# Fusing a state space layer's exit with the next layer's projection into one pipeline over tiles

### Which function is being tuned?

```python
y = y * rsqrt(mean(y*y, -1) + 1e-05) * rms_w        # end of _mamba2, 32 channels a group
ym = y @ W_out
ym = ym + skip_scale * xs
ym = _layernorm(ym, ln_w, ln_b)
x  = x + (ym @ proj_w + proj_b)                     # exit of the state space layer
t  = _ln_t(x)                                       # start of the second attention
h  = (t @ W_gat).reshape(M, HEADS, NUM_EXPERTS)
a_src = (h * att_src).sum(-1)
a_dst = (h * att_dst).sum(-1)                       # later read per edge, by its node
```

### What was edited?

`mamba_out` takes over the work of `heads` for the second layer, and the call of `heads` is dropped there; the first layer still uses it. Per tile, the second norm (hn) reads x straight from the buffer of the result in SBUF. PE's list has eight stages, ACT's nine, DVE's eight. The two norms have a mean bank each and share one bank for the variance: nm's variance of tile i also waits for hn's Ln of tile i-3, and hn's variance of tile i for nm's Ln of tile i+2. The two parities of the table rows share one bank, too. SP issues all loads and stores of x, in a list written out without a loop; POOL has only the scatters, and ACT issues the stores of xn and of the table as `heads` did. The constants of the second part are loaded and prepared ahead of the tiles. The core of the diff, where "..." marks what is left out:

```diff
 class Norm:
-    def __init__(self, nc, room, name, mean_w, eps, source, arrived, dest, dest_free):
+    def __init__(self, nc, room, name, mean_w, eps, source, arrived, dest, dest_free, var=None, var_free=None):
-        self.var=room.pb(name+"_var",[P,T])
+        self.var=room.pb(name+"_var",[P,T]) if var is None else var
+        self.var_free=var_free
...
         self.logged.before(pe,i,1)
+        if self.var_free: self.var_free(pe,i)
...
 def mamba_out(...)
+        vP=r.pb("vP",[P,T])
+        hp=r.pb("hp",[P,2,4,HW])
+        def rows_free(dve,i,par):
+            stored(dve,xn_stored,i,par)
+            rows.before(dve,i,2)
-        nm=Norm(...,lambda i,par:nn[:,par,:],lambda e,i,par: projected.before(e,i,2))
+        nm=Norm(...,lambda i,par:nn[:,par,:],lambda e,i,par: projected.before(e,i,2),
+                vP[:,:],lambda e,i: hn.logged.of(e,i-3))
+        hn=Norm(nc,r,"hn",mw[:,:],eps[:,0:1],lambda i,par:xo[:,par,:],lambda e,i,par: added.of(e,i),lambda i,par:xn[:,par,:],rows_free,
+                vP[:,:],lambda e,i: nm.logged.of(e,min(i+2,TILES-1) if isinstance(i,int) else i+2))
...
         def _(sp):
+            def load_x(i):
+                added.before(sp,i,2)
+                sp.dma_start(xt[:,i%2,:],x[:,i*T:(i+1)*T]).then_inc(x_in[i%2],16)
+            def store(i):
+                added.of(sp,i)
+                sp.dma_start(x_out[:,i*T:(i+1)*T],xo[:,i%2,:]).then_inc(x_out_in[i%2],16)
+            for k in range(TILES+5):
+                if k<TILES: load(k)
+                if 0<=k-3<TILES: load_x(k-3)
+                if k>=5: store(k-5)
...
         def _(pe):
+            def table_rows(i,par):
+                hn.normed.of(pe,i)
+                copied.before(pe,i,2)
+                for q in range(4):
+                    last=nc.tensor.matmul(hp[:,par,q,:],xn[:,par,q*P:(q+1)*P],w[:,:],start=True,stop=True,skip_group_check=True)
+                last.then_inc(rows.sem,1)
-            lagged(pe,TILES,[mean_square,mix,lambda i,p:nm.pe_mean(pe,i,p),lambda i,p:nm.pe_var(pe,i,p),project],last_first=True)
+            lagged(pe,TILES,[mean_square,mix,lambda i,p:nm.pe_mean(pe,i,p),lambda i,p:nm.pe_var(pe,i,p),project,lambda i,p:hn.pe_mean(pe,i,p),lambda i,p:hn.pe_var(pe,i,p),table_rows],last_first=True)
...
         def _(act):
+            def leave(i,par):
+                rows.of(act,i)
+                stored(act,t_stored,i,par)
+                sent_done.before(act,i,2)
+                nc.scalar.copy(hs[:,par,:,:],hp[:,par,:,:]).then_inc(copied.sem,1)
+                nc.scalar.dma_start(xn_out[:,bass.ds(i*T,T)],xn[:,par,:]).then_inc(xn_stored[par],16)
+                copied.of(act,i)
+                nc.scalar.dma_start(table[bass.ds(i*T,T),:].rearrange("(q p) f -> p q f",p=P),hs[:,par,:,:]).then_inc(t_stored[par],16)
-            lagged(act,TILES,[square,root,lambda i,p:None,lambda i,p:nm.act_square(act,i,p),lambda i,p:nm.act_root(act,i,p)],last_first=True)
+            lagged(act,TILES,[square,root,lambda i,p:None,lambda i,p:nm.act_square(act,i,p),lambda i,p:nm.act_root(act,i,p),lambda i,p:None,
+                              lambda i,p:hn.act_square(act,i,p),lambda i,p:hn.act_root(act,i,p),leave],last_first=True)
...
         def _(dve):
             def add_x(i,par):
...
+                hn.centred.before(dve,i,2)
-            lagged(dve,TILES,[scale,add_skip,lambda i,p:nm.dve_centre(dve,i,p),norm,add_x],last_first=True)
+            lagged(dve,TILES,[scale,add_skip,lambda i,p:nm.dve_centre(dve,i,p),norm,add_x,lambda i,p:hn.dve_centre(dve,i,p),lambda i,p:hn.dve_scale(dve,i,p),lambda i,p:None],last_first=True)
         def _(pool):
-            def load(i,par):
...
+            for i in range(TILES):
+                copied.of(pool,i)
+                pool.sem_inc(send_gate,1)
+                for q in range(4):
+                    k=i*4+q
+                    pool.indirect_dma_start(ad,bass.IndirectOffsetOnAxis(ap=keep.start_row[:,k:k+1],axis=0),hs[:,i%2,q,20:24],None).then_inc(sent[i%2],16)
+                if i: landed_rows(i-1)
+            landed_rows(TILES-1)
...
-        project(1,x3)
```

More of the change, by code:

```diff
@@ L2040, with mamba_out @@
 PADT=TOK+2
-def mamba_out(nc, y, xs, x, wo, rms, skip, lnw, lnb, pw, pb, same_mean, ones, x_out, tag="m3"):
+def mamba_out(nc, y, xs, x, wo, rms, skip, lnw, lnb, pw, pb, same_mean, ones, x_out, wg, att, xn_out, table, keep, ad, tag="m3"):
     with ExitStack() as ctx:
@@ L2054, in mamba_out @@
         xo=r.sb("xo",[P,2,T])
+        xn=r.sb("xn",[P,2,T])
+        hs=r.sb("hs",[P,2,4,HW])
         wos=r.sb("wo",[P,2,P])
@@ L2063, in mamba_out @@
         mw=r.sb("mw",[P,P])
+        w=r.sb("w",[P,HW])
+        at=r.sb("att",[P,32])
+        prod=r.sb("prod",[P,2,16])
         eps=r.sb("eps",[P,1])
@@ L2067, in mamba_out @@
         qP=r.pb("qP",[P,T])
+        vP=r.pb("vP",[P,T])
+        hp=r.pb("hp",[P,2,4,HW])
         w_in=r.sem("w_in")
+        w_prod=r.sem("w_prod")
         ready=r.sem("ready")
@@ L2072, in mamba_out, with stored @@
         x_in=r.pair("x_in")
-        out=Stores(r,"out")
-        squared,meaned,logged,rooted,scaled,mixed,skipped,affine,projected,added=r.flags("squared meaned logged rooted scaled mixed skipped affine projected added")
-        nm=Norm(nc,r,"n",mw[:,:],eps[:,0:1],lambda i,par:ym[:,par,:],lambda e,i,par: skipped.of(e,i),lambda i,par:nn[:,par,:],lambda e,i,par: projected.before(e,i,2))
+        x_out_in,xn_stored,t_stored=r.pair("x_out"),r.pair("xn_out"),r.pair("t_out")
+        def stored(eng,sems,i,par):
+            if not (isinstance(i,int) and i<2): eng.wait_ge(sems[par],(i-par)*8)
+        sent=r.pair("sent")
+        send_gate=r.sem("send_gate")
+        squared,meaned,logged,rooted,scaled,mixed,skipped,affine,projected,added,rows,copied,sent_done=r.flags("squared meaned logged rooted scaled mixed skipped affine projected added rows copied sent_done")
+        def rows_free(dve,i,par):
+            stored(dve,xn_stored,i,par)
+            rows.before(dve,i,2)
+        nm=Norm(nc,r,"n",mw[:,:],eps[:,0:1],lambda i,par:ym[:,par,:],lambda e,i,par: skipped.of(e,i),lambda i,par:nn[:,par,:],lambda e,i,par: projected.before(e,i,2),
+                vP[:,:],lambda e,i: hn.logged.of(e,i-3))
+        hn=Norm(nc,r,"hn",mw[:,:],eps[:,0:1],lambda i,par:xo[:,par,:],lambda e,i,par: added.of(e,i),lambda i,par:xn[:,par,:],rows_free,
+                vP[:,:],lambda e,i: nm.logged.of(e,min(i+2,TILES-1) if isinstance(i,int) else i+2))
         block=ctx.enter_context(nc.Block())
@@ L2078, in _, with load @@
         def _(sp):
[L2079 to L2088, removed]
+            for d,v in ((wos[:,:,:],wo),(rm[:,:],rms),(sk[:,:],skip.partition_broadcast(P)),(lw[:,:],lnw),(lb[:,:],lnb),(pws[:,:],pw),(pbs[:,:],pb),(sm[:,:],same_mean),(mw[:,:],ones),
+                        (w[:,0:16],wg),(at[:,:],att.partition_broadcast(P))):
+                sp.dma_start(d,v).then_inc(w_in,16)
+            def load(i):
+                scaled.before(sp,i,2)
+                sp.dma_start(yt[:,i%2,:,:],y.rearrange("q p n -> p q n")[:,:,i*T:(i+1)*T]).then_inc(y_in[i%2],16)
+                skipped.before(sp,i,2)
+                at_=i//TPI*PADT+i%TPI*T+2
+                sp.dma_start(xst[:,i%2,:],xs[:,at_:at_+T]).then_inc(s_in[i%2],16)
+            def load_x(i):
[8 more added lines that the diff above has]
+                if k>=5: store(k-5)
+            for sems in (x_out_in,xn_stored,t_stored):
+                for v in sems: sp.wait_ge(v,TILES//2*16)
         @block.tensor
@@ L2091, in _ @@
             nm.pe_start(pe)
-            for f in (meaned,mixed,projected): f.start(pe)
-            pe.wait_ge(w_in,16*9)
-            pe.wait_ge(ready,1)
+            hn.pe_start(pe)
+            for f in (meaned,mixed,projected,rows): f.start(pe)
+            pe.wait_ge(w_in,16*11)
+            pe.wait_ge(ready,3)
             def mean_square(i,par):
@@ L2115, in _ @@
             nm.act_start(act)
-            for f in (squared,logged,rooted): f.start(act)
-            act.wait_ge(ready,1)
+            hn.act_start(act)
+            for f in (squared,logged,rooted,copied): f.start(act)
+            act.wait_ge(ready,3)
             def square(i,par):
@@ L2134, in _ @@
             nm.dve_start(dve)
+            hn.dve_start(dve)
             for f in (scaled,skipped,affine,added): f.start(dve)
-            dve.wait_ge(w_in,16*9)
+            dve.wait_ge(w_in,16*11)
             nc.vector.memset(eps[:,:],1e-5)
+            for k in range(2):
+                nc.vector.tensor_tensor(prod[:,k,:],w[:,0:16],at[:,16*k:16*k+16],ALU.mult).then_inc(w_prod,1)
+            dve.wait_ge(w_prod,2)
+            for k in range(2):
+                nc.vector.tensor_reduce(w[:,16+4*k:20+4*k],prod[:,k,:].rearrange("p (h e) -> p h e",e=4),AX.X,ALU.add).then_inc(ready,1)
             for q in range(2):
@@ L2156, in add_x, with landed_rows @@
                 landed(dve,x_in,i,par)
-                out.done.before(dve,i,2)
+                stored(dve,x_out_in,i,par)
```

(14 more changed lines are left out.)

### What does the profiler show before the change?

The page is one execution under the profiler, slowest core; times in us unless marked ns, Lnnn a source line. Parts: engine busy times, 40 slices in busy tenths (PEclk is TensorE's granted clock), DMA queues, the critical chain, the costliest instruction groups (busy, mean ns, idle before and its releaser), DMA issues. The chain is left out here.

```text
span 17979.5 us, 237539 instructions
## 1 busy us (share of the span) xinstructions
PE 7273.0 (40%) x86506; PEld 3911.3 (22%) x86506; DVE 7920.9 (44%) x12617; ACT 4027.1 (22%) x6749; POOL 9760.8 (54%) x10003
## 2 busy tenths in 40 slices
PE   0179701422112221125799999873222112221114
PEld 0123301211111111012255555331111011111112
DVE  9978589511111111147588888641111111111128
ACT  0123201211000111003665656551111001111000
POOL 0012588777777777771110101147777777777764
PEclk9589855666556666567899999986666566665556
DMA  1011211422222222235211111343222222222226
GB/s 47 0 51 43 78 37 15 104 65 61 57 54 58 61 61 59 53 102 181 69 49 47 49 47 49 122 132 70 61 61 61 54 58 57 61 61 57 54 57 220
DMA packets 949418, 1207.43 MB, mean 67 GB/s; under 512 B 371956, under 2 KB 587092, under 8 KB 929236
## 3 DMA queue, kind: packets, MB, share of 16 engines
q1 hardware_dynamic: 394036, 571.90, 9.8%
q10 hardware_dynamic: 225888, 444.68, 7.3%
q0 software_dynamic: 328768, 179.97, 7.3%
HBM read 672.45 MB, written 523.25 MB: 67 GB/s over the span
## 5 line engine op out<-in xcount | busy, mean ns | idle before, releaser
L963 POOL DMA_INDIRECT g_got<-table,g_ring x8192 | 8040.0, 981 | 2518.7 <-issue 2489.1
L1160 DVE TENSOR_TENSOR g_z<-g_gs,g_adm 128x512 f32<-128x512 f32 x64 | 44.0, 688 | 6003.3 <-DMA g_gs<-rows 6003.3
L1004 PE MATMUL g_ffn<-g_xn,g_w 128*128 128x512 f32 x1024 | 559.8, 691 | 3962.7 <-ACT g_hid L1018 3936.6
L1004 PE MATMUL g0s_turn<-g_xn,g_w 128*128 128x512 f32 x1024 | 557.3, 688 | 3309.5 <-ACT g0s_ei L1018 3308.3
L1116 ACT ACTIVATE g_low<-g_z 128x512 f32<-128x512 f32 x64 | 38.5, 601 | 6722.5 <-DVE g_z L1160 6710.6
L529 POOL DMA_INDIRECT m2b_got<-dst,k_blki x256 | 243.6, 951 | 2174.7 <-DVE m2b_le L541 2114.1
L1004 PEld LDWEIGHTS g_ffn<-g_xn,g_w 128*128 128x128 f32 x1024 | 191.9, 216 | 4284.5 <-ACT g_hid L1018 4189.7
L1004 PEld LDWEIGHTS g0s_turn<-g_xn,g_w 128*128 128x128 f32 x1024 | 190.4, 215 | 3630.2 <-ACT g0s_ei L1018 3561.0
L1295 POOL DMA_INDIRECT g_tot<-state,k_last_row x512 | 579.0, 1131 | 156.1 <-issue 156.1
L529 POOL DMA_INDIRECT cb_got<-dst,k_blki x256 | 251.0, 981 | 725.0 <-DVE cb_le L541 661.9
L909 POOL DMA_INDIRECT ad<-h_hs,k_start_row x512 | 502.7, 982 | 240.6 <-issue 150.6
(11 more groups left out here) (437 smaller groups left out, 18327.7 us busy)
## 6 DMA issues: line engine op xcount, KB each, us to landing
g_got<-table,g_ring POOLq DMA_INDIRECT x8192
ffn<-g_y ACTq DMA_DIRECT2D x128, 1024.0 KB, 4.8
g_yin<-ffn SPq DMA_DIRECT2D x128, 1024.0 KB, 7.5
rows<-g_got SPq DMA_DIRECT2D x512, 192.0 KB, 1.9
g_gs<-rows ACTq DMA_DIRECT2D x64, 1536.0 KB, 6.3
state<-g_out ACTq DMA_DIRECT2D x64, 1536.0 KB, 5.4
h_x<-x SPq DMA_DIRECT2D x128, 256.0 KB
xn<-h_xn ACTq DMA_DIRECT2D x128, 256.0 KB
```

The source lines that it names most:

```text
L963: pool.indirect_dma_start(self.got[:,par,k,:],None,self.table,bass.IndirectOffsetOnAxis(ap=self.ring[:,par,k:k+1].bitcast(u32),axis=0)).th ...
L1004: TE.matmul(self.hP[:,f,:],self.w1[:,e,f*P:f*P+P],self.xs[:,par,:],start=True,stop=True).then_inc(self.up,1)
L1160: V.tensor_tensor(z[:,:,:],gs[:,par,:,16:20],adm[:,:,:],ALU.add).then_inc(shaped.sem,1)
```

### What were the times without the change?

| what | value |
|---|---|
| median of 3 runs | 17989.77 us |
| the profiled execution's own time | 17981.01 us |
| its span, first to last instruction | 17979.5 us |
| mean granted TensorE clock over the span | 0.704 |
| PE, DVE, ACT, POOL busy over the span | 40%, 44%, 22%, 54% |
| HBM read, written | 672.45 MB, 523.25 MB |

### What was predicted before the run?

The prediction took ACT's in-order chain through DVE as the bound, 11.4 us a tile; start 60, 56 tiles 638, end 63 and 1.3 ahead sum to 762 against 863.8, a gain of 101: 17889 us, range 17840 to 17965.

### Did it help?

Change in run time: -0.5%.

| | before | after |
|---|---|---|
| median of 7 runs | 17983.3 us (17969.37 to 18017.68) | 17895.7 us (17872.07 to 17922.04) |
| profiled execution: own time, span | 17981.0, 17979.5 | 17886.6, 17885.0 |
| first square to the next block's first issue | 863.8 us | 774.4 us |
| HBM read | 672.45 MB | 655.61 MB |

The ratio of the times is 0.995 with a 95% interval of 0.9939 to 0.996: faster by 0.5%, 88 us by the medians. The forecast was 17889, 101 us less than the median of the three runs that it had. The 16.8 MB that are no longer read are the second load of x (32768 × 128 values of 4 bytes).

A forecast was written before the change was run, and what follows sets the result against it.

The forecast's parts named there:

- two detours through DVE: Per tile, nm's and hn's squares on ACT each wait for DVE's centring behind its scale; idle about 2.0 and 1.6 us.
- the rival with a partial loss of clock: PE's first three matmuls behind its pause run slower, making the bank's loop 12.2 us a tile; 17934 us, chance 0.18.
- 56 full tiles, 11.4 each: 638: Steady part of the merged block: ACT's chain, old part 7.09, new part 4.21, plus 0.1 us not shown.
- Start: 60: Filling the pipeline: 26.7 us to nm's first Ln, then two steps of 7.5, one of 8, one of 10.5.
- End: 63: Draining: steps of 10.4, 8.1, 8.1, three of 5.5, last tile 6.3, scatters 5.3, exit 4.5; plus 4 for low clock.
- Two more loads and small products: 1.3: Two more weight loads and the constants' small products ahead of the first square, estimated at 1.3 us.
- PE's pause of 2.7 us: PE idles some 2.7 us each tile ahead of nm's variance, waiting for hn's Ln to free the shared bank.
- The issue on ACT, 0.42 with its gap to the next operation: ACT's issue of the table's DMA, 0.39 us plus 0.03 to the next operation, counted in each tile's period.
- the rival that called issue and copy hidden: Table's issue and copy on ACT cost nothing, period 10.8 us; 34 us more gain, 17855 us, chance 0.12.
- The bank's round trips on the path: Rival: shared variance bank makes the norms run one behind the other, 12.8 us a tile; 17967, no change, chance 0.10.
- Slower, PE at the low level: Rival: PE at low clock from nm's variance to mean square, loop 14.8 us, 190 us more; 18079, chance 0.10.
- POOL and SP at nothing: POOL's scatters, 5.26 us a tile, and SP's x and y queue lie hidden under the 11.4 us period.

The follow-up runs named there:

- 5: act_order: changed kernel with ACT's order in a round changed, hn's Ln and Exp ahead of copy and issues, hn's square after nm's Exp; 9.51 us a tile, ratio 0.9875.
- 1: warm: changed kernel plus one constant 512-column matmul on PE right ahead of nm's variance, result overwritten; 11.34 us a tile, block 752.5 us.
- 2: own_bank: changed kernel with both mean-square halves in one bank, the freed bank going to nm's variance so no norm shares; 11.34 us a tile, block 752.5 us.
- 3: half_mix: changed kernel with the second half's matmul of the mixing projection left out; 11.92 us a tile at clock 0.86, block 781.4 us.
- experiment 4: sp_table: changed kernel with the issue of the table's DMA moved from ACT's queue to SP's; 10.48 us a tile, ratio to before 0.9918.
- 6: order_sp: changed kernel with both ACT's new order (5) and the table's DMA issue moved to SP; 9.51 us a tile, 17766.9 us.
- 8: dve_order: on top of ACT's new order (5), DVE centres nm's tile ahead of the previous tile's scale and affine; 9.51 us a tile, ratio to before 0.9882.
- no_scatter: Changed kernel with the scatter of a_dst left out, POOL only passing on the buffer's flag; 11.72 us a tile, block 767.7 us.

### Why was the prediction right?

**The mechanism held in the main.** ACT's chain with its two detours through DVE sets the period, PE waits for hn's Ln ahead of nm's variance, the scatters come in bursts with POOL idle between them, and the clock stays above 0.9. Its bound was shown by taking it away: ACT's order alone (5) took 2.2 us off a tile, 1.8 of it beyond the clock's 0.39. But a sign that the prediction named for being wrong came too: ACT waits for PE ahead of the Ln pair (L2127 before, L2168 now) on 22 of 51 tiles. The forecast and the rival with a partial loss of clock hold side by side, tile by tile.

**The sum, term by term.** The forecast's 762 us from the first square on came out as 774.4, 12 more. That it came so close is in part luck, since the end's 9 less take back half of the tiles' 19 more.
- *56 full tiles, 11.4 each: 638.* Measured 657.0. This is the term that was mis-sized. The chain itself was right: with the clock at full, tiles alternate between 11.25 and 11.42 us, 11.34 in the mean (1, 2). Its two halves, on the second tile above: nm's Ln to the copy 6.99 (11656.87 to 11663.86) against the forecast's 7.09, and copy to nm's Ln 4.35 (11652.52 to 11656.87) against 4.21 and 0.1. On top came the clock, 0.39 us a tile or 22 us in 56, which the forecast had put into a rival.
- *Start: 60.* Measured 63.8: 25.9 up to nm's first Ln, then steps of 7.4, 9.0, 10.2 and 11.3, the last three longer than the forecast's 7.5, 8 and 10.5.
- *End: 63.* Measured 53.6. From the last nm's Ln to the last hn's Ln it took 11.3, and not three steps of 5.5, and the 4 added for PE at the low clock did not come on top, though the granted clock of the last 28 us was 0.72.
- *Two more loads and small products: 1.3.* They lie ahead of the first square, outside the 774.4; the distance from the last L1858 of the block before (L1856 there) to the first square grew from 46.0 to 47.9.

The block's gain is 89.4 us, the span's 94.5, the medians' 88. That the three agree is luck as well: outside the block the two profiled executions differ by +11.5 us ahead of the 2.4 ms block, −15.0 in it, +1.9 between the two and −3.5 behind.

**PE's pause of 2.7 us.** It was 2.4 to 2.6 behind a tile at full clock and 1.6 to 1.7 behind a slow one. The rival that gave 12.2 a tile was right on the slow tiles (12.40, some 11.99), and its remark that a slower PE pauses less is why it was wrong on the others. On a slow tile PE lost 1.7 us from nm's variance to the end of the mean square (6.92 us on the first tile above, 5.22 on the second), where the rival had 2.0. Experiments 1 to 3 show pause and clock as cause and effect from both sides. Why 7 of the 29 long pauses cost nothing stays open.

**The issue on ACT, 0.42 with its gap to the next operation.** It was of the right kind: the rival that called issue and copy hidden fell with experiment 4, which gave 0.86 us, the issue with its 0.37 of waiting for the copy. The Trainium skill (DMA: Bandwidth & Descriptors, on issuing engines not being separate DMA queues) calls the sequencer's time usually small relative to the DMA. Here the issue is 0.45 us, and experiments 4 and 6 show that with its wait it costs 0.86 or nothing, according to whether it stands in the cycle.

**The bank's round trips on the path.** Not so in this order (2), but they became the bound as soon as ACT's detours were covered (8). The forecast's sum for this loop was about right: 10.2 us, 0.79 of it copy and issue, which ACT's new order takes out of the loop; that leaves 9.4, and 9.51 was measured.

**Slower, PE at the low level.** It did not come, at a pause of 3.44 us either (3). The Trainium skill (TensorE: Matmul & The Clock Gate, A second HAM failure mode) tells of a clock that swings where PE idles for short stretches while it cycles through banks. That is borne out in its kind: the clock swung behind the pauses at the shared bank, and it stood at 1.00 without the sharing (2), but also with it once a matmul stood in the pause (1). In size it was 0.39 us a tile here, not the 3.4 of that rival.

**POOL and SP at nothing.** Held: no_scatter gives 11.72, and in the middle stretch no engine that computes waits for y, xs, x or a store.

### What carries over to other kernels?

Add up the cycles of a pipeline, and not the busy time of its engines: each cycle goes in order through engines and buffers, and only the longest counts. An edit outside it gives nothing (order_sp, dve_order), and the second longest says how much an edit in it can give. An in-order engine that starts a step and waits for its answer is best given another tile's work in between. And a gain of half a per cent is judged in the block's own trace, since an untouched block can differ by nearly as much from one execution to the next.

### What did the runs show of the hardware?

- The granted clock can alternate from tile to tile. Behind a PE pause of 2.57 us two passes took 1.71 us and the next four 2.93; behind 1.67 us 1.02 and 1.88; behind 3.44 us 2.05 for the first two. Of the 29 pauses of 2.4 to 2.6 us in the middle stretch 22 were followed by slow passes, of the 22 of 1.6 to 1.7 none. The kernels whose longest pause was 1.5 to 1.7 us on every tile (warm, own_bank, sp_table) stood at 1.00.
- So more work on PE made the block 22 us shorter (warm), and less work made it 7 us longer (half_mix).
- An issue that waits for the operation just ahead of it on ACT took 0.9 to 1.0 us from that operation's start to the next operation's, of which the issue was 0.45; on SP the same issue took 0.54 and cost nothing.
- An unchanged block of 2.4 ms differed by 80 us between executions (clock 0.98 and 0.95).
